# A hybrid transformer layer stack on eight cores: the second half's shift on GpSimd, reordered attention slots, and row maxima by reductions

**Profiler page.** One profiled execution on the slowest core, in us unless ns is written; L12 is line 12 of the kernel. 1 busy time (PEld: TensorE's weight loads), 2 busy tenths in 40 slices (PEclk: granted clock), 3 DMA queues, 4 the chain that ended last, 5 costly groups with the idle time before them and its releaser, 6 DMA issues.

```text
span 389.1 us, 6496 instructions; the slowest of 8 cores (387.8 to 389.1 us)
## 1 busy us (share of the span) xinstructions
PE 369.1 (95%) x2181; PEld 283.5 (73%) x2181; DVE 273.2 (70%) x650; ACT 221.0 (57%) x486; POOL 199.5 (51%) x202
## 2 busy tenths in 40 slices
PE   8979999999999999999999999999798989999897
PEld 7846877778778778787778677777465767667686
DVE  3796796679768678767867887827566966771942
ACT  1768757376565465764666654442337486781532
POOL 2448575556666365566477675742408366520500
PEclk9999999999999999999999999999999999999999
DMA  7960102017020010000000000260000000000001
GB/s 183 293 220 3 55 0 69 1 40 230 8 67 2 0 54 3 1 2 0 2 0 3 0 1 3 89 207 2 0 0 3 0 3 0 0 2 0 3 0 56
DMA packets 9522, 15.59 MB, mean 40 GB/s; under 512 B 2705, under 2 KB 6418, under 8 KB 9362
## 3 DMA queue, kind: packets, MB, share of 16 engines
q1 hardware_dynamic: 8946, 14.92, 12.5%
q10 hardware_dynamic: 544, 0.26, 0.2%
HBM read 14.65 MB, written 0.52 MB: 39 GB/s over the span
## 4 chain that ended last, share of the span: by engine, by line
PE 81%; DVE 10%; issue 3%; ACT 3%; DMA 1%; POOL 1%; SPq 0%; DVEq 0%; POOLq 0%; ACTq 0%
PE proj L985 15%; PE ps_w L1096 11%; PE ps_o L1057 7%; PE ps_s L1036 7%; PE ps_o L1051 7%; PE ps_y_c L2051 5%; PE ps_u L1070 5%; PE ps_b_c L2058 3%; PE ps_b_c L2028 2%; DVE part_max_c L1750 2%; PE ps_f_c L1966 2%; PE ps_f_c L1987 2%; DMA x_sb<-in_x 1%; PE bank_b L1396 1%; PE bank_a L1396 1%
## 5 line engine op out<-in xcount | busy, mean ns | idle before, releaser
L911 POOL TENSOR_TENSOR swapped<-swapped,sin_sb 128x512 f32<-128x512 f32 x40 | 52.9, 1327 | 37.9 <-ACT swapped L794 37.9
L935 POOL TENSOR_TENSOR v_dec_lo<-v_dec,v_dec_hi 128x512 fp32r<-128x512 f32 x28 | 36.7, 1309 | 40.8 <-ACT v_dec_hi L829 40.7
L985 PE MATMUL proj<-xnT_hi,wkq_hi 128*128 128x512 f32 x74 | 43.3, 585 | 0.0
L925 POOL TENSOR_TENSOR q_dec<-qT,outer_sb 128x512 f32<-128x512 f32 x28 | 40.8, 1458 | 4.1 <-DVE qT L589 2.5
L1859 POOL TENSOR_TENSOR probs_lo_c<-probs_c,probs_hi_c 128x512 fp32r<-128x512 f32 (+3 forms) x29 | 27.8, 977 | 18.5 <-ACT probs_hi_c L1902 18.3
L793 ACT ACTIVATE swapped<-proj 64x512 f32<-64x512 f32 x37 | 22.0, 595 | 26.2 <-PE proj L985 25.9
L818 ACT ACTIVATE v_dec<-v_rows,vdecay_sb 128x128 f32<-128x128 f32 x112 | 35.6, 389 | 0.3
L838 ACT ACTIVATE oT_hi<-ps_o 128x512 fp32r<-128x512 f32 x28 | 16.6, 594 | 32.0 <-PE ps_o L1057 32.0
L1057 PE MATMUL ps_o<-scores,v_rows 128*128 128x512 f32 x64 | 32.8, 595 | 0.9 <-DVE scores L622 0.9
L1036 PE MATMUL ps_s<-qT,kT 128*128 128x512 f32 x64 | 33.3, 602 | 0.3
L631 DVE TENSOR_TENSOR oT_lo<-ps_o,oT_hi 128x512 fp32r<-128x512 f32 x28 | 19.3, 689 | 19.9 <-ACT oT_hi L838 19.9
(11 more groups left out here) (306 smaller groups left out, 971.8 us busy)
## 6 DMA issues: line engine op xcount, KB each, us to landing
raw_wo<-in_wo SPq DMA_DIRECT2D x4, 512.0 KB, 3.7
w<-in_w SPq DMA_DIRECT2D x2, 1024.0 KB
raw_kq<-in_wkq SPq DMA_DIRECT2D x3, 640.0 KB, 3.9
x_sb<-in_x SPq DMA_DIRECT2D x4, 256.0 KB, 6.1
rope_c<-in_a_rope SPq DMA_DIRECT2D x1, 1024.0 KB, 7.3
decay_sb<-in_decay SPq DMA_DIRECT2D x1, 768.0 KB, 10.4
outer_sb<-in_outer SPq DMA_DIRECT2D x1, 768.0 KB, 11.4
sel_in_c<-in_a_sel SPq DMA_DIRECT2D x1, 768.0 KB, 6.6
```

Of the source, the lines that this page charges most:

```text
L911: nc.gpsimd.tensor_tensor(swapped[:, r % NSWAP, :], swapped[:, r % NSWAP, :], sin[:, f * HALF:(f + 1) * HALF], ALU.mult)\
L925: nc.gpsimd.tensor_tensor(q_dec[:, s % 2, :, :], qT[:, f, :, i * P:(i + 1) * P], outer[:, g * GROUP:(g + 1) * GROUP, :], ALU.mult).then_in ...
L935: nc.gpsimd.tensor_tensor(v_dec_lo[:, n % 2, :], v_dec[:, n % 2, :], v_dec_hi[:, n % 2, :].bitcast(F32), ALU.subtract)\
L985: last = nc.tensor.matmul(dst, lhs(k, a), rhs(k, b), start=i == 0, stop=i == len(PRODUCTS) - 1)
```

**Starting point.**

- median of 3 runs: 393.42 us (391.63 to 393.46)
- profiled execution: 390.94 us; span of its slowest core 389.1 us
- TensorE busy: 369.1 us, 95% of the span
- VectorE, ScalarE, GpSimd busy: 70%, 57%, 51%
- granted TensorE clock, 8 cores: 0.993 to 1.000
- share of the chain that ended last: TensorE 81%, VectorE 10%, ScalarE 3%, GpSimd 1%

**Task.**

```python
x = x + attn_a(layernorm(x), wq, wk, wv, wo)      # 4 batches, 1024 rows, 256 columns
x = x + ffn(layernorm(x), W_r, ...)               # the router picks 64 of a batch's 1024 rows, gelu FFN on those
x = x + attn_b(layernorm(x), Wq, bq, ..., bo)
x = x + ffn(layernorm(x), W_r, ...)

def attn_a(x, ...):      # 16 query heads, 4 key heads of 128: rope, then a decayed linear attention
    scores = einsum('bhid,bhjd->bhij', qi, ki) * diag
    o = scores @ vi + (qi * q_dec) @ kv
    kv = blk * kv + (ki * k_dec).T @ vi
def attn_b(x, ...):      # 16 query heads of 16 summed into 4 key heads: rope, causal softmax
    att = softmax(where(mask, scores, -inf));  y = att @ v;  return y @ Wo + bo
def layernorm(x):        return (x - mean) / sqrt(var + 1e-5)
```

**Patch.** GpSimd computes the shift of x's second half (a negation and a product) right behind the root, where VectorE did it in one operation behind the rotation of the second slot. The first key head's steps take weight parts 0 and 1 together in step 1 and none in step 2. In the softmax attention's opening, V comes first and K2 and K3 ahead of the maxima; P(1,0) comes ahead of Z(0,0); V(1,0) moves from step 10 to step 6, ahead of Z(0,1). The last steps of the row maxima (a maximum of two sources, a negation, a difference) become four reductions over one source each, with one wait fewer. Four warm-up products behind the second X are gone, four fewer run at the first three places of the tail (5, 5, 3 become 4, 3, 2), and six more run behind the last output slot (8 becomes 14).

```diff
-PARTS_IN_FIRST_STEPS = [[[], [0], [1], [2]], [[3], [], [], [4]]]
+PARTS_IN_FIRST_STEPS = [[[], [0, 1], [], [2]], [[3], [], [], [4]]]
...
-            def shift_of_second():
-                dve.wait_ge(rstd_ready, HALVES)
-                nc.vector.scalar_tensor_tensor(shift[:, :], moments[:, CHUNKS:T, 0], -1.0, rstd[:, 1, :], ALU.mult, ALU.mult)\
-                  .then_inc(shift_ready, 1)
...
             take_slot(0, 2)
             rotate_add(0, 1)
-            shift_of_second()
...
             def normalise_second():
+                act.wait_ge(rstd_ready, HALVES)
                 act.wait_ge(shift_ready, 1)
...
+            def shift_of_second():
+
+                nc.gpsimd.tensor_scalar(minus_mean[:, :], moments[:, CHUNKS:T, 0], -1.0, None, ALU.mult).then_inc(mean_negated, 1)
+                pool.wait_ge(rstd_ready, HALVES)
+                pool.wait_ge(mean_negated, 1)
+                nc.gpsimd.tensor_tensor(shift[:, :], minus_mean[:, :], rstd[:, 1, :], ALU.mult).then_inc(shift_ready, 1)
...
             root(1)
+            shift_of_second()
...
-WARM_X = {("X", 0, DK - 1): 4, ("X", 1, DK - 1): 4}
-WARM_TAIL = {"values": 5, ("Y", 1, 1): 5, ("U", 1, 0): 3, ("O", 1, 1): 8, ("W", 1, 0): 10, ("W", 1, 1): 16, "sums": 2}
+WARM_X = {("X", 0, DK - 1): 4}
+WARM_TAIL = {"values": 4, ("Y", 1, 1): 3, ("U", 1, 0): 2, ("O", 1, 1): 14, ("W", 1, 0): 10, ("W", 1, 1): 16, "sums": 2}
...
-    steps[-1] += [("K", 0, 0), ("K", 0, 1), ("Q", 0, 0)] + maxima[0] + [("V", 0, 0)]
-    steps[-1] += [("K", 0, 2), ("K", 0, 3), ("Q", 0, 1), ("Z", 0, 0)] + [("P", 1, ab) for ab in range(2)]
+    steps[-1] += [("V", 0, 0)] + [("K", 0, h) for h in range(2)] + [("Q", 0, 0)] + [("K", 0, h) for h in range(2, 4)] + maxima[0]
+    steps[-1] += [("Q", 0, 1), ("P", 1, 0), ("Z", 0, 0), ("P", 1, 1)]
     spread(maxima[1], 1, 5)
-    steps[6] += [("Z", 0, 1)]
     spread([("K", 1, 0), ("K", 1, 1), ("Q", 1, 0)], 5, 7)
+    steps[6] += [("V", 1, 0), ("Z", 0, 1)]
     spread(maxima[2], 8, 14)
-    steps[10] += [("V", 1, 0)]
...
-        row_max = sb("row_max", [P, NKV, T])
+        row_max = sb("row_max", [P, ST, HP, 2])
...
-                nc.vector.tensor_tensor(row_max[:, heads, tiles], w.part_max[:, heads, tiles, 0], w.part_max[:, heads, tiles, 1],
-                                        ALU.max).then_inc(max_step, 1)
-                dve.wait_ge(max_step, 3 * u + 1)
-                top = row_max[:, heads, tiles].rearrange("p h t -> p t h")
+                parts = w.part_max[:, heads, tiles, :].rearrange("p h t s -> p t h s")
                 hi, lo = (w.minus_max[:, tiles, p, MAX_ROW + i:MAX_ROW + i + PART + 1:PART] for i in range(2))
-                nc.vector.tensor_scalar(hi, top, -1.0, None, ALU.mult).then_inc(max_step, 1)
-                dve.wait_ge(max_step, 3 * u + 2)
-                nc.vector.scalar_tensor_tensor(lo, top, -1.0, hi.bitcast(F32), ALU.mult, ALU.subtract).then_inc(max_step, 1)
+                with nc.allow_low_precision(reason="high and low parts in fp32r, sums of one or two terms"):
+                    nc.vector.tensor_reduce(row_max[:, :, :, 0].bitcast(F32R), parts, AX.X, ALU.max, negate=True)
+                    nc.vector.tensor_reduce(row_max[:, :, :, 1], parts, AX.X, ALU.max)
+                    nc.vector.tensor_reduce(hi, parts, AX.X, ALU.max, negate=True).then_inc(max_step, 1)
+                    dve.wait_ge(max_step, 2 * u + 1)
+                    nc.vector.tensor_reduce(lo, row_max[:, :, :, :], AX.X, ALU.add, negate=True).then_inc(max_step, 1)
...
-                    if (kind, a, b) == ("M", 0, 0):
+                    if (kind, a, b) == ("V", 0, 0):
                         dve.wait_ge(w.ready, w.READY)
...
-                    pe.wait_ge(max_step, 3 * (UNITS.index((a, b)) + 1))
+                    pe.wait_ge(max_step, 2 * (UNITS.index((a, b)) + 1))
```

More of the change, by code:

```diff
@@ L367, in layer1 @@
         shift = sb("shift", [P, CHUNKS])
+        minus_mean = sb("minus_mean", [P, CHUNKS])
         xnT = [sb(f"xnT_{part}", [P, DK, S], F32R) for part in ("hi", "lo")]
@@ L430, in layer1 @@
         shift_ready = sem("shift_ready")
+        mean_negated = sem("mean_negated")
         xn_ready = sem("xn_ready")
```

**Outcome.** Change in run time: -1.2%.

The changed kernel took 389.01 us, the median of four executions (386.98 to 389.45), where the kernel before took 393.17 us (391.63 to 393.46). The ratio is 0.9883, 95% interval 0.9847 to 0.9919. The profiled execution took 388.78 us; its cores spanned 383.0 to 386.4 us. Four other executions, three of them of the kernel before, took 409 to 441 us with a clock of 0.80 to 0.94 on cores of one die or both; all medians and ratios leave them out.

A forecast was written before the change was run, and what follows sets the result against it. TensorE, busy for 95% of the span, was taken to bound the kernel. Gains of 1.2 (start), 0.5 (opening), 2.2 (maxima) and 0.4 us (tail) sum to 4.3, taken as 4: 389.4 us, range 387.0 to 392.3.

The forecast's parts named there:

- the reductions: Last steps of the row maxima: reductions read one source, so most of TensorE's 2.5 us wait comes back, 2.2 us.
- The reason given: Row maxima: two-source VectorE operations may wait for a whole GpSimd addition, while reductions read one source; behind the 2.2 us.
- The attention's opening: Values (1.79 us) and two placements (0.94 us) move into time in which TensorE waits; 0.5 us of a possible 2.
- as late as before: Attention's opening: VectorE makes the values under GpSimd's two bias additions, so the maxima behind them still end near 286.5.
- the 2.9 and 1.5 us: Attention's opening: TensorE's waits in the chain, 2.9 us for the rotation and 1.5 us for ScalarE, as room for moved work.
- the sum: All gains together: 4.3 us, taken as 4 because later slots may absorb some.
- The start: Normalisation can start some 2.9 us earlier, but the first masks gain only the shift's 1.25 us from VectorE's queue; 1.2 us.
- the two weight parts: Start, first key head's steps: moving these weight parts gains nothing.
- The tail: Four warm-ups of 0.23 us leave the chain of waits, but sums and reciprocals fill part of the gap; 0.4 us.

**Why the prediction was right in size, and where its steps missed.**

The forecast was 389.4 us, 4 us less than before; measured were 389.01 us and 4.2 us less.

**The main cause is the reductions.** They were forecast at 2.2 us. Put alone into the kernel before, they brought 393.98 us down to 390.28 us, ratio 0.9898 (0.9845 to 0.9951), where the whole change had 0.9883 (0.9847 to 0.9919). All the rest of the change together adds nothing that these intervals can tell. The spans of single cores, which the drops of the slowest one blur less, say a little more: their median is 389.2 us in the kernel before (17 executions), 386.3 us with the reductions alone and 384.2 us with the whole change (four executions each). So the rest gains some 2 us on a middle core, and the slowest core lets less of it through. In the trace, the stretch from the first exponential product to the last placement of the queries went from 42.7 to 40.1 us with the reductions alone (40.0 with the whole change), and TensorE's 2.5 us of waiting for the last steps of the maxima disappeared. The old steps had taken 1.26, 0.93 and 0.65 us beside GpSimd; a reduction takes 0.17 us beside it.

**The reason given was too coarse.** The forecast took it that operations with two sources wait for GpSimd and that reductions, with one source, don't. The negation of the old steps has one source and took 0.93 us beside GpSimd against 0.17 us with GpSimd idle, and four casts, one source each, took 4.78 us under two additions of GpSimd, against 0.50 us without. What didn't wait is the reduction. The Trainium skill says why, on the page "SBUF — State Buffer", section "SBUF: two separate sides": a VectorE operation in a two-port performance mode, or with two SBUF inputs, takes a port pair which GpSimd also needs, and whoever comes second is blocked for the other's whole instruction. By the Trainium skill's page "VectorE: DVE Perf Modes", section "The perf-mode tier table", the reduction has only the plain mode, while `tensor_scalar`, the negation here, has a faster one in fp32, which takes both ports. With these two rules the traces agree: the negation took 0.93 us beside GpSimd, the reduction 0.17 us.

**The order of the slots is a second way to part of the same gain.** Among others the values of the second half, 1.9 us of TensorE's products, now run ahead of the placement that waited for the maxima. With the old steps of the maxima this order takes the stretch from 42.7 to 40.95 us; with the reductions it takes it from 40.1 to 40.0 us. The two gains, 2.6 and 1.75 us, don't add up. Which of the moved slots brings the 1.75 us was not run.

**The attention's opening (from its first projection product to its first exponential product): the mechanism was right, the outcome was not.** The forecast saw that the values would stand under GpSimd's bias additions, and still counted 0.5 us of gain, as the maxima would end near 286.5 us, "as late as before". That reading was wrong: before, they ended at 284.2 us, 6.4 us behind the start of the additions, and now at 285.75 us, 8.8 us behind it. The room was overrated too: the 2.9 and 1.5 us that the forecast gave TensorE as waits are mostly work of VectorE and ScalarE, and TensorE itself stood still for 1.2 and 1.0 us. These waits shrank to 0.4 us, but as the casts took 4.78 us, the products of the maxima waited 1.6 us for VectorE, and TensorE's clock then fell to half for 3.4 us on every core of that execution. The opening took 20.6 us instead of 19.1. One core of the changed kernel with the shift back on VectorE kept its clock there and took 18.9 us, 0.2 us less than before; so the order itself gains a little, and a drop of 3.4 us costs up to 1.7 us. With the bias additions moved behind the rotation no core had a drop there, and the opening took 16.6 us; the additions then held up the second half's values, and that lost more than was won. The step that failed is this term: 0.5 us of gain forecast, 1.5 us of loss measured, from the late maxima and from a clock that the sum took as fixed. In a second profiled execution of the kernel before the slowest core did worse: it had a drop of 6.8 us in the opening, which took 22.35 us.

**The start (from VectorE's first normalisation to the fifth output): 1.2 us forecast; 2.6 us on a core that keeps its clock, nothing on the slowest.** The forecast took the shift's 1.25 us out of VectorE's queue. On cores that keep their clock the second mask came 1.1 us earlier, counted from the first normalisation, and the fifth output 2.6 us earlier. Of that, 1.0 us belongs to the two weight parts, which the forecast had put at nothing: with the parts alone put back, the stretch to the fifth output took 49.3 us instead of 48.3. The other 1.6 us belong to the shift. But an early shift leaves TensorE idle for 1.9 us ahead of the first scores, and on 5 of 8 cores its clock then fell to half for 3.4 or 6.8 us. These cores took 49.9 to 51.1 us, those with the longer drop no less than the 50.9 us of before. The time is that of the slowest core, and it was one of them in each of seven profiled executions. With the shift back on VectorE no core had the drop, all took 49.95 us, and the kernel took 388.55 us: the move to GpSimd shows no gain in the time. There four cores had longer drops in the opening (6.8 us; the opening took 21.2 to 21.5 us), which may have hidden a gain or a loss at the start; why they were longer stays open.

**The tail: 0.4 us forecast, 0.47 us measured** (5.20 to 4.73 us from the last value product to the last output product), from four warm-ups fewer on the chain, by the forecast's account; no run has them alone.

**What the sum did not have is the clock of the kernel before.** From profile to profile the slowest core gained only 2.7 us, from 389.1 to 386.4, since that execution of the kernel before had one drop on eight cores. A second profiled one took 394.81 us. Its slowest core, 393.1 us, compared with the changed kernel's slowest, 386.4 us: 2.7 us in the maxima, 1.8 us in the opening (22.35 to 20.6), 1.3 us in the FFN (30.8 to 29.5), 0.5 us in the tail, 0.4 us in the units, nothing at the start. In the changed kernels 0 of 64 profiled cores had a drop behind the last output slot, in the kernels with the old tail 8 of 24. The six added warm-ups don't look like the cause, as with eight instead of fourteen there was none either on eight cores, though TensorE's wait at this place was 1.8 us again (1.9 before, 0.5 with fourteen), and the ratio was 0.9836 (0.9777 to 0.9895); but eight cores are few. What does it stays open. The agreement of forecast and time, 4 against 4.2 us, is partly luck: the start and the opening fell some 3 us short of the forecast, and the clock that the kernel before loses in the tail and now and then in the opening, with 0.4 us in the units and 0.5 us more than forecast in the maxima, made up for it.

**What to carry to other kernels.**

Look at how long a tiny VectorE operation takes with GpSimd idle and with GpSimd busy: here it was a factor of seven on a chain that TensorE waits for, and reductions could stand in for the operations that wait. Before work is pulled forward on a side engine, ask what TensorE does between getting it and its next product: here new waits of 1.6 to 1.9 us brought clock drops on many cores, and the drops gave back what the earlier start had won. Where two changes remove the same wait, test each alone, as their gains don't add.

**What the runs showed of the hardware that was not expected.**

- Where TensorE stood still for 1.9 us ahead of the first scores, the clock fell on 30 of 56 cores, for 3.4 or 6.8 us; with about the same total of waits (2.9 against 2.8 us) broken up by transposes it fell on none of 32. Against cores of the same kernel without it, a drop of 3.4 us cost 1.1 to 2.0 us and one of 6.8 us 2.3 to 3.5 us.
- The same wait in the same kernel cost one core a drop and its neighbour none, so cores with the same program differed by 3.4 us in one execution (383.0 to 386.4 us).
- A cast with one source was held up by GpSimd as operations with two are: four casts of 64 columns took 4.78 us instead of 0.50.
